# Graph network stack: flags, backward results and reciprocals of the softmax scans in PSUM

## The diff under test

`goes_p` (833 columns of PSUM from bank 5 on) takes the flags of both directions of the maximum and later those of the sum: the backward flags are the forward ones moved by one edge, so a plane and one more column hold both. ScalarE copies them. `pushed_p` (bank 0) holds the flags of the first scan, copied by VectorE. `BW_P` (banks 0 to 4) takes the backward results and later the reciprocals. Values, forward results and the other planes stay in SBUF. The carried starts move to other columns of bank 6, and the waits follow.

```diff
+        ps_flat = ps_all[:, :, :].rearrange("p b n -> p (b n)")
+        BW_P = ps_flat[:, 0:HEADS * EPP].rearrange("p (h j) -> p h j", j=EPP)
+        goes_p = ps_flat[:, 5 * 512:5 * 512 + EPP + 1]
+        flags_p = [goes_p[:, n:n + EPP] for n in range(2)]
+        pushed_p = ps_flat[:, 0:EPP]
+        ps_start = ps[6][:, 400:416]
...
+            act.wait_ge(picks_summed, 2 * NIT)
+            act.activation(goes_p[:, 0:EPP], NF, ACT.Copy).then_inc(scan_act, 1)
+            act.activation(goes_p[:, EPP:EPP + 1], NB[:, EPP - 1:EPP], ACT.Copy).then_inc(scan_act, 1)
             act.wait_ge(scan_exp, 1)
             act.activation(EXP_, EXP_, ACT.Exp).then_inc(scan_act, 1)
+            act.wait_ge(scan_dve, 6)
+            act.activation(goes_p[:, 0:EPP], CF, ACT.Copy).then_inc(scan_act, 1)
+            act.activation(goes_p[:, EPP:EPP + 1], CB[:, EPP - 1:EPP], ACT.Copy).then_inc(scan_act, 1)
             act.wait_ge(scan_exp, 2)
             act.activation(XLP, XLP, ACT.Exp).then_inc(scan_act, 1)
...
-                        v.tensor_tensor_scan(to[d][:, h, :][:, ways[d]], goes_on[d][:, ways[d]], values[:, h, :][:, ways[d]],
+                        v.tensor_tensor_scan(to[d][:, h, :][:, ways[d]], (flags_p[d] if k else pushed_p)[:, ways[d]], values[:, h, :][:, ways[d]],
                                              initial(d, h), *operations(take_max)).then_inc(dve_step, step.up())
...
+            v.tensor_copy(pushed_p, CF).then_inc(dve_step, step.up())
             v.wait_ge(dve_step, step.n)
             scan(*pushed_values)
...
-            scan(1, AL, (FW, BW), True)
-            v.tensor_tensor(FW, FW, BW, ALU.max).then_inc(dve_step, step.up())
+            v.wait_ge(scan_act, 2)
+            scan(1, AL, (FW, BW_P), True)
+            v.tensor_tensor(FW, FW, BW_P, ALU.max).then_inc(dve_step, step.up())
...
-            v.wait_ge(scan_act, 2)
+            v.wait_ge(scan_act, 5)
             v.wait_ge(scan_exp, 2)
 
-            scan(2, EXP_, (FW, BW), False)
-            v.tensor_tensor(FW, FW, BW, ALU.add).then_inc(dve_step, step.up())
+            scan(2, EXP_, (FW, BW_P), False)
+            v.tensor_tensor(FW, FW, BW_P, ALU.add).then_inc(dve_step, step.up())
...
+            v.wait_ge(scan_act, 6)
             v.tensor_tensor(FW, FW, XLP, ALU.add).then_inc(dve_step, step.up())
             v.wait_ge(dve_step, step.n)
-            v.reciprocal(BW, FW).then_inc(dve_step, step.up())
-            v.wait_ge(dve_step, step.n)
-            v.tensor_tensor(edge_by_edge(EX, HEADS), EXP_, BW, ALU.mult)
-            v.tensor_tensor(edge_by_edge(XL, HEADS), XLP, BW, ALU.mult).then_inc(scan_exp, 1)
+            v.reciprocal(BW_P, FW).then_inc(dve_step, step.up())
+            v.wait_ge(dve_step, step.n)
+            v.tensor_tensor(edge_by_edge(EX, HEADS), EXP_, BW_P, ALU.mult)
+            v.tensor_tensor(edge_by_edge(XL, HEADS), XLP, BW_P, ALU.mult).then_inc(scan_exp, 1)
```

More of the change, by code:

```diff
@@ L337, in gnn_stack @@
         ps_s = ps_all[:, 6:8, :].rearrange("p c n -> p (c n)")
+        ps_flat = ps_all[:, :, :].rearrange("p b n -> p (b n)")
[4 more added lines that the diff above has]
+        ps_start = ps[6][:, 400:416]
+        assert HEADS * EPP <= 5 * 512 and EPP < 512 + 400
         ps_l = [ps_all[:, 1 + 2 * s:1 + 2 * s + TP, 0:HEADS * TN].rearrange("p k (h n) -> p k h n", h=HEADS) for s in range(2)]
@@ L617, in gnn_stack @@
         EXP_ = planes(2 * HEADS, HEADS)
-        FW, BW = planes(3 * HEADS, HEADS), planes(4 * HEADS, HEADS)
+        FW = planes(3 * HEADS, HEADS)
         FILLP = planes(3 * HEADS, 2 * HEADS)
@@ L1870, in scan_turns @@
                 for d in range(dirs):
-                    mm = pe.transpose(ps[6][:, 8 * d:8 * d + n], carry[0:n, d, d:d + P], ident[0:n, 0:n])
+                    mm = pe.transpose(ps_start[:, 8 * d:8 * d + n], carry[0:n, d, d:d + P], ident[0:n, 0:n])
                 mm.then_inc(scan_pe, 1)
@@ L2327, in sums @@
                     weights(p, 0, p)
-                v.wait_ge(scan_act, 2 + HEADS)
+                v.wait_ge(scan_act, 6 + HEADS)
                 bases = bases_of(regs[0:2 * AH], 0, FIRST)
@@ L2781, in scan_run @@
                 n, dirs = SCANS[k]
-                goes_on = ((NF, NB) if take_max else (CF, CB))
                 for d in range(dirs):
                     for h in range(n):
-                        v.tensor_tensor_scan(to[d][:, h, :][:, ways[d]], goes_on[d][:, ways[d]], values[:, h, :][:, ways[d]],
+                        v.tensor_tensor_scan(to[d][:, h, :][:, ways[d]], (flags_p[d] if k else pushed_p)[:, ways[d]], values[:, h, :][:, ways[d]],
                                              initial(d, h), *operations(take_max)).then_inc(dve_step, step.up())
@@ L2822, in scan_again @@
                 for d in range(dirs):
-                    op = v.tensor_copy(start[:, 8 * d:8 * d + n], ps[6][:, 8 * d:8 * d + n])
+                    op = v.tensor_copy(start[:, 8 * d:8 * d + n], ps_start[:, 8 * d:8 * d + n])
                 op.then_inc(scan_dve, 1)
```

## What the kernel has to compute

```python
alpha = a_src[row2] + a_dst[col2] + a_edge
alpha = jnp.where(alpha >= 0, alpha, NEG_SLOPE * alpha)
m = jax.ops.segment_max(alpha, col2, num_segments=n)
ex = jnp.exp(alpha - m[col2])
denom = jax.ops.segment_sum(ex, col2, num_segments=n)
attn = ex / denom[col2]
msg = attn[:, :, None] * xp[row2]
agg = jax.ops.segment_sum(msg, col2, num_segments=n)
...
```

## The kernel as it stood

| quantity | value |
|---|---|
| median of 3 runs | 3248.39 us (3245.28 to 3255.02) |
| span of the profiled execution | 3225.4 us |
| VectorE (DVE) busy | 1535.4 us, 48% |
| GpSimd (POOL) busy | 1435.4 us, 45% |
| TensorE (PE) busy | 2421.9 us, 75% |
| ScalarE (ACT) busy | 826.1 us, 26% |
| chain that ended last | PE 42%, POOL 26%, issue 11%, DMA 11% |
| largest line of that chain | POOL rows L940, 24% |

### One profiled run, no edit

How to read it: one execution, slowest core, us unless ns; L and a number is a source line. 1 busy time by engine, 2 the same in 40 slices (tenths; PEclk the granted TensorE clock), 3 DMA queues, 4 the chain that set the end, 5 groups by cost and what they waited for, 6 DMA issues and landing times.

```text
span 3225.4 us, 60495 instructions
## 1 busy us (share of the span) xinstructions
PE 2421.9 (75%) x17774; PEld 1951.3 (60%) x17775; DVE 1535.4 (48%) x3512; ACT 826.1 (26%) x1247; POOL 1435.4 (45%) x1502
## 2 busy tenths in 40 slices
PE   3799999899999944999969993999301077777765
PEld 2677777687788724888858881333101066666644
DVE  5677776433211274333343335888871033333367
ACT  0088888555000241000010001444111000000033
POOL 4522222123000031212224447777887777777775
PEclk9899999998999966999989995999755555555578
DMA  5589999823888527888779994444344344444411
GB/s 161 142 267 297 293 294 296 283 66 93 267 282 281 189 58 238 270 268 267 231 241 293 290 274 131 138 136 139 108 126 133 105 107 107 107 106 107 100 38 43
DMA packets 437649, 594.53 MB, mean 184 GB/s; under 512 B 156263, under 2 KB 286516, under 8 KB 437046
## 3 DMA queue, kind: packets, MB, share of 16 engines
q1 hardware_dynamic: 254379, 386.03, 39.5%
q10 hardware_dynamic: 132995, 132.97, 13.1%
q0 software_dynamic: 50208, 74.70, 9.5%
HBM read 460.05 MB, written 133.83 MB: 184 GB/s over the span
## 4 chain that ended last, share of the span: by engine, by line
PE 42%; POOL 26%; issue 11%; DMA 11%; ACT 4%; DVE 3%; SPq 1%; ACTq 1%; DVEq 0%; POOLq 0%
POOL rows L940 24%; PE ps L1646 23%; PE ps L1526 3%; DMA slices<-adjacency 3%; PE ps L1517 3%; PE ps L1587 2%; ACT wide L1157 2%; ACT slices L1157 2%; DMA x_rows<-yb 2%; PE ps L1801 1%; PE ps L1712 1%; PE ps L1713 1%; PE ps L1683 1%; DMA rows<-x_rows,src_i 1%; DMA adjacency<-wide 1%
## 5 line engine op out<-in xcount | busy, mean ns | idle before, releaser
L940 POOL DMA_INDIRECT rows<-x_rows,src_i x832 | 862.6, 1037 | 255.9 <-issue 248.2
L1646 PE MATMUL ps<-slices,wide 128*128 128x250 f16 x7350 | 827.7, 271 | 40.5 <-DMA slices<-adjacency 40.4
L1646 PEld LDWEIGHTS ps<-slices,wide 128*128 128x128 f16 x7350 | 715.8, 98 | 128.1 <-issue 22.6
L1587 PE MATMUL ps<-sums_b,rows 128*128 128x57 f32 x800 | 195.1, 423 | 263.9 <-DMA rows<-x_rows,src_i 188.8
L1587 PEld LDWEIGHTS ps<-sums_b,rows 128*128 128x128 f32 x800 | 178.2, 328 | 280.7 <-issue 165.9
L975 POOL TENSOR_TENSOR ea_one<-ea,ones 128x64 f32<-128x64 f32 x250 | 128.4, 514 | 406.2 <-DMA ea<-in_edge_attr 369.9
L1526 PE MATMUL ps<-rows,sums_b 128*32 128x128 f32 x2000 | 277.8, 285 | 13.6 <-DMA ea<-in_edge_attr 7.3
L2316 DVE TENSOR_TENSOR wide<-wide,ps 128x57 f32 x416 | 89.3, 215 | 381.4 <-PE ps L1587 352.5
L1587 PE MATMUL ps<-sums_b,slices 128*128 128x57 f32 x864 | 205.5, 418 | 70.7 <-DVE sums_b L2304 70.6
L1526 PEld LDWEIGHTS ps<-rows,sums_b 128*32 128x32 f32 x2000 | 205.4, 113 | 63.4 <-issue 49.4
L1587 PEld LDWEIGHTS ps<-sums_b,slices 128*128 128x128 f32 x864 | 196.5, 333 | 71.3 <-DVE sums_b L2304 71.0
(11 more groups left out here) (379 smaller groups left out, 3530.3 us busy)
## 6 DMA issues: line engine op xcount, KB each, us to landing
slices<-adjacency SPq DMA_DIRECT2D x525, 437.5 KB, 5.3
rows<-in_edge_attr SPq DMA_DIRECT2D x250, 256.0 KB
adjacency<-wide ACTq DMA_DIRECT2D x91, 437.5 KB, 4.1
adjacency<-slices ACTq DMA_DIRECT2D x84, 437.5 KB, 3.8
x_of_edges<-rows SPq DMA_DIRECT2D x108, 256.0 KB, 2.2
slices<-x_of_edges ACTq DMA_DIRECT2D x108, 256.0 KB
rows<-x_rows,src_i POOLq DMA_INDIRECT x832
xb<-x_rows SPq DMA_DIRECT2D x100, 125.0 KB
```

Of the source, the lines that this page charges most:

```text
L940: pool.indirect_dma_start(out=packed[i][:, c, :], out_offset=None, in_=table, in_offset=bass.IndirectOffsetOnAxis(ap=rows_of, axis=0)).the ...
L1587: mm = pe.matmul(ps_a[i][:, width * h:width * (h + 1)], of[:, n, :], weighted[:, i, n, :, :].rearrange("p h w -> p (h w)"), start=(c == 0) ...
L1646: mm = pe.matmul(ps_d[b], high_low[:, part, QS * s + q, :], slices[:, s, PN * q:PN * (q + 1)], start=(s == 0 and q == 0 and part == 0), st ...
```

## Timing with the edit

New time over old: 0.992, so faster.

The changed kernel takes 3221.5 us (median of 4 runs, 3216.54 to 3226.11) against 3246.84 us for the kernel before (median of 4 runs, the three of the table of before and one more, 3243.83 to 3255.02): a ratio of 0.992, 95% interval 0.9904 to 0.9935, which is 21 to 31 us. The span of the profiled execution is 3218.3 us.

A forecast was written before the change was run, and what follows sets the result against it. The prediction took GpSimd's 832 gathers to set the end. Scans 21 us, maximum and sum 3 us, and products 4.5 us made about 28 us, so 3248 - 28 = 3220 us, range 3213 to 3234.

The forecast's parts named there:

- Scan time is hidden, and the gathers set the end: From 1951 to 3066 us, 832 GpSimd gathers set the end; after its softmax scans VectorE idles 127 us.
- The scans lengthen the gathers when both inputs are in SBUF: During a scan pass with both inputs in SBUF a gather takes 1.53 us, against 0.947 us undisturbed.
- The scans are worth 21 us: Six softmax scan passes of about 11.2 us, 67 us: some 36 gathers each 0.58 us too long, 21 us.
- The maximum and the sum are worth about 3 us: The softmax's two-input maximum and sum lose about 1.5 us each to held gathers, 3 us.
- the two products 4.5 us: Softmax products of 3.5 us each: two gathers in 7 us would become five or six, 4.5 us gained.
- The condition is that both inputs lie in SBUF: VectorE holds an SBUF path GpSimd needs whenever both inputs come from SBUF; under L2771, read as PSUM-fed, gathers keep 0.95 us.
- The scan's own 1.9 us stays: Each softmax scan on VectorE was expected to keep its 1.9 us with a PSUM input.
- The flag copies take about 1 us: Added flag copies, about 1 us each, fall on ScalarE while idle and once on VectorE in the hidden stretch.
- After the last gather nothing changes: The part of the kernel behind the last gather was expected to stay the same.
- The feared way to a slower kernel: PSUM-fed scans over three times as long, 134 us or more extra on VectorE, use up 127 us idle; slower 0.02.
- The 3275 us: Time near which the kernel could end if over three times longer PSUM-fed scans still held GpSimd back.

## Looking back

### Why the prediction was right

The main cause: GpSimd's 832 gathers run back to back and set the end, and a VectorE scan or two-input operation that takes both data inputs from SBUF holds them up. With one input in PSUM it does not. The change freed all 36 long scans and four long two-input operations, the stretch from the start of the first gather to the start of the last fell from 1115.0 to 1087.3 us, 27.7 us, and the time fell from 3246.8 to 3221.5 us, 25.3 us. The prediction said 28 us and 3220 us. That the time came within 1.5 us of it is in part luck, as the four runs of the changed kernel spread over 9.6 us. Point by point:

- Scan time is hidden, and the gathers set the end. Shown by a run: with 36 scans of 1.93 us added to the changed kernel, 69 us on VectorE, it took 3217.2 us, no longer than the 3221.5 us without them. VectorE's wait for the first fresh rows shrank from 97.1 to 34.2 us in exchange.
- The scans lengthen the gathers when both inputs are in SBUF. Shown by the same added scans in the kernel before, with flags in SBUF: gathers of 1.54 us under them, and 21.6 us more.
- The scans are worth 21 us, 36 gathers too long by 0.58 us each. In the trace of the kernel before, 36 gathers were held by long scans and lasted 20.6 us longer than as many free ones of 0.945 us. With the scans' flags alone put back into SBUF, the gathers' stretch was 21.3 us longer than with the whole change, and the time 3237.7 us, 16.2 us longer.
- The maximum and the sum are worth about 3 us, the two products 4.5 us, as five or six gathers start under the products where two did. Two did before and six did after. With the backward results and the reciprocals alone put back into SBUF, the stretch grew by 6.9 us, but the time, 3220.7 us, does not show it. These are terms of one experiment; it does not split them further.
- The condition is that both inputs lie in SBUF. It was read from an operation of another shape, and a count of all SBUF streams would have fitted the rows too. It was settled afterwards: with the flags in SBUF, scans that write to PSUM kept the gathers at 1.47 to 1.54 us as well. It is not the only condition: instructions with one data input held gathers too, as told at the end.
- The scan's own 1.9 us stays. Medians of the first passes: 1865 ns with both inputs in SBUF, 1865 ns with the flag in PSUM, 1873 ns with flag and result in PSUM.
- The flag copies take about 1 us, on ScalarE while it idles and once on VectorE. Measured: 0.87 us and 0.85 us with 0.16 us each for the last column on ScalarE, 1.01 us on VectorE, all ahead of the wait of 97.1 us that hides them.
- After the last gather nothing changes. From the start of the last gather to the end: 159.3 us before, 161.0 us after.

The feared way to a slower kernel, scans at three times their length with a PSUM input, did not come: no scan grew by more than 13 ns in the median. The 3275 us that the prediction put beside it was not worked out from any row.

The Trainium skill, "SBUF — State Buffer", section "Who interferes with whom", says that a VectorE instruction with two SBUF inputs contends with a GpSimd instruction that reads SBUF, since its second input comes through a read interface that the two share, and that one with at most one SBUF input, outside the 2-port modes, does not. The traces agree for the scans: the gathers, which take their row numbers from SBUF (`src_i`), last 1.47 to 1.54 us under back-to-back scans with both inputs in SBUF and 0.94 to 0.96 us under those with the flag in PSUM. The same section tells of a probe in which `tensor_tensor` did not stall a DMA issued by GpSimd; here each SBUF-to-SBUF `tensor_tensor` of 2.76 us in the softmax does: gathers last 2.36 to 2.55 us under them before the change instead of 0.95 us, and for indirect gathers that measurement decides.

### What to carry to other kernels

Where a chain of GpSimd-issued indirect DMAs sets the end, look at which VectorE instructions lengthen them, and put one of two SBUF inputs into PSUM: the instruction need not get faster for the kernel to. One SBUF input is no proof that an instruction is harmless, as the last part shows. Look at each gather's duration in the timeline beside what VectorE does then, and count the saving as gathers times their excess, not as VectorE time. Before such a count, check that the gathers stay back to back further on; here a wait of 127 us on VectorE's side showed that VectorE would not be the next to set the end.

### What the runs showed of the hardware

A held gather does not last a fixed time longer; it falls into step with VectorE. The held gathers ended 0.74 to 0.76 us after the end of a long scan and 0.77 to 0.82 us after that of a long `tensor_tensor`. Under back-to-back scans of 1.92 us, gathers started 1.84 us apart (1.54 us and 0.30 us), one to a scan, against 1.25 us apart when free. A gather that started within 0.1 us of a scan's start was not held: in the kernel before, one started at 2318.56 us, under the scan pass that began at 2318.48 us, and lasted 0.95 us; the three others of that kind in its trace lasted 0.94 or 0.95 us. For a `tensor_tensor` this does not hold: with the backward results and reciprocals back in SBUF, a gather that started 0.08 us after the start of the sum of the two directions lasted 3.49 us. And under the reciprocal of 15.75 us, one SBUF input and the result in SBUF, all gathers lasted 0.94 or 0.95 us before the change. So among the scans, the long two-input operations and the reciprocal, the cost to GpSimd goes by where the inputs lie, and the length of the instruction sets how long the next gather may have to wait.

Two inputs in SBUF are not the only way to hold a gather. In a stage that the change leaves alone, VectorE compares f16 numbers of an SBUF plane with one value per partition (TENSOR_SCALAR, 128x2048 in 0.75 us, three in a row). Its timeline after the change, then GpSimd's:

```profile
2046.47 2.08 DVE L2771 TENSOR_SCALAR slices<-wide,slot_p 128x2048 f16<-128x2048 f16 x3 [1.09 <-ACT wide L1319]
2048.48 2.45 DVE L2784 SCALAR_TENSOR_TENSOR aT<-hT,seg_i,ps 102x1024 f16<-102x1024 uint8 x2
```

```profile
2046.62 1.43 POOL L947 DMA_INDIRECT rows<-x_rows,src_i  x1 [0.30 <-issue]
2048.35 1.02 POOL L947 DMA_INDIRECT rows<-x_rows,src_i  x1 [0.30 <-issue]
2049.67 0.94 POOL L947 DMA_INDIRECT rows<-x_rows,src_i  x1 [0.30 <-issue]
```

All 102 gathers that started under such an instruction lasted 1.01 to 1.43 us and ended 0.81 us after the end of one. Against free gathers of 0.945 us that is 26.5 us, before the change as after it, and about as much as the change gained. Under the next instruction, which has an input in PSUM, the gather at 2049.67 us is free again. What freeing the held ones would bring was not tested. A copy of 2496 f32 columns from SBUF to SBUF in 1.45 us holds as well: the gather that was still held by the two-input instruction before it, 5.27 us long in all, ended 0.81 us after the end of the copy. A reduction of 832 columns in 1.00 us, with one input in SBUF too, held nothing (0.94 us), and neither did the reciprocal. What sets these one-input instructions apart, no run shows.

The hold is one-sided here: the scans took 1865 ns while they held gathers up and 1865 ns while they did not.
